# Second attention: statistics ahead of the loop, stacks of three slots, longer step distances, products in halves

### What is the reference?

```python
mu = jnp.mean(x, axis=-1, keepdims=True)
var = jnp.var(x, axis=-1, keepdims=True)
xn = (x - mu) / jnp.sqrt(var + 1e-05) * ln_g + ln_b
q = (xn @ Wq + bq).reshape(B, S, H, dh)
k = (xn @ Wk + bk).reshape(B, S, H, dh)
v = (xn @ Wv + bv).reshape(B, S, H, dh)
p = (pe @ Wp).reshape(S, H, dh)
content = jnp.einsum('bihd,bjhd->bhij', q + u_bias, k)
pos = jnp.einsum('bihd,jhd->bhij', q + v_bias, p)
pos = _relative_shift(pos)
attn = jax.nn.softmax((content + pos) * scale, axis=-1)
head = jnp.einsum('bhij,bjhd->bihd', attn, v).reshape(B, S, Dm)
return head @ Wo + bo
```

### What does the change do?

The statistics of all 32 row tiles are taken ahead of the loop (two tiles at step 0, thirty at step 4), where before each batch took its own. The stacks have three slots of 16 rows for each head and not four, which leaves out the product of the two low parts; six loads fill a stack and not eight. q of the position scores is split and stored ahead of q of the content scores. The probabilities have four buffers and not two, the turn of the probabilities comes at `LEAD + 4`, and the batch's products stand further behind their sources, each product in two halves a step apart.

```diff
-    SPLIT_T, PROJECT_Q, PROJECT_K, PROJECT_V = 3, 5, 7, 9
-    STORE_Q, STORE_QV, STORE_K = 10, 11, 13
+    SPLIT_T, PROJECT_Q, PROJECT_K, PROJECT_V = 3, 7, 10, 16
+    STORE_QV, STORE_Q, STORE_K = 11, 12, 14
     LOAD = 15
     PRE = LOAD + 6
     LEAD = PRE + 9
-    PV = LEAD + 5
-    TURN_O, PROJECT_O = 59, 61
-    LAG = 62
+    TURN = LEAD + 4
+    PV = LEAD + 7
+    TURN_O, PROJECT_O = 69, 77
+    LATE = TURN_O // H
+    LAG = 79
+    SLOTS = 3
+    LOADS = 2 * SLOTS
...
-        prob = [room.sb(f"prob{i}", [P, W]) for i in range(2)]
+        prob = [room.sb(f"prob{i}", [P, W]) for i in range(4)]
...
-        ao = room.sb("ao", [P, 2, C])
+        ao = [room.sb(f"ao{i}", [P, 2, C]) for i in range(2)]
...
+        norms = [(0, slice(0, 2)), (4, slice(2, NT))]
...
-            return v, hd // 2, slice(hd % 2 * R, hd % 2 * R + R)
+            return v, hd // 2, slice(hd % 2 * R, hd % 2 * R + SLOTS * DH)
...
-            par, slot = 1 - k // 4, 3 - k % 4
+            par, slot = 1 - k // SLOTS, SLOTS - 1 - k % SLOTS
...
-                if has(lag) and 0 <= (u - lag) % H < 8 // parts:
+                if has(lag) and 0 <= (u - lag) % H < LOADS // parts:
...
-                load("qv", s, u, has, LOAD, 4)
+                load("qv", s, u, has, LOAD, SLOTS)
...
                 if first(u, has, PROJECT_Q):
                     b = has.per(PROJECT_Q, H)
                     wait(pe, xl_ready, b + 1)
+                    wait(pe, a_taken, b - LATE + 1)
...
-                    columns("q").then_inc(q_summed, 1)
+                    columns("q", 0)
+                if first(u, has, PROJECT_Q + 1):
+                    columns("q", 1).then_inc(q_summed, 1)
...
                 if first(u, has, PROJECT_O):
-                    wait(pe, al_ready, has.per(PROJECT_O, H) + 1)
-                    tokens(aT, "o").then_inc(y_summed, 1)
+                    b = has.per(PROJECT_O, H)
+                    wait(pe, al_ready, b + 1)
+                    wait(pe, k_taken, min(b + LATE + 1, B) if isinstance(b, int) else b + LATE + 1)
+                    tokens(aT, "o", 0)
+                if first(u, has, PROJECT_O + 1):
+                    tokens(aT, "o", 1).then_inc(y_summed, 1)
...
-                if has(LEAD + 3):
-                    v, _, _ = item(u, LEAD + 3)
-                    wait(pe, exped, s - LEAD - 2)
-                    wait(pe, pT_done[v % 2], has.per(LEAD + 3, 2))
+                if has(TURN):
+                    v, _, _ = item(u, TURN)
+                    wait(pe, exped, s - TURN + 1)
+                    wait(pe, pT_done[v % 2], has.per(TURN, 2))
...
-                if first(u, has, 1):
-                    b = has.per(1, H)
-                    wait(act, var_ready, b + 1)
-                    wait(act, shift_ready, b)
-                    act.activation(root[:, :], var[:, :], ACT.Sqrt).then_inc(root_ready, 1)
+                for i, (at, tiles) in enumerate(norms):
+                    if isinstance(s, int) and s == at + 1:
+                        act.wait_ge(var_ready, i + 1)
+                        act.activation(root[:, tiles], var[:, tiles], ACT.Sqrt).then_inc(root_ready, 1)
...
-                if first(u, has, 0):
-                    b = has.per(0, H)
-                    wait(dve, xn_ready, b * 2)
-                    for t in range(2):
-                        dve.bn_stats(st[:, t, :], h[:, bass.ds(b * 2 + t, 1), :].rearrange("p o c -> p (o c)")).then_inc(st_done, 1)
...
+                for i, (at, tiles) in enumerate(norms):
+                    if isinstance(s, int) and s == at:
+                        for n in range(tiles.start, tiles.stop):
+                            dve.bn_stats(st[:, n, :], h[:, n, :]).then_inc(st_done, 1)
```

More of the change, by code:

```diff
@@ L1578, in attention1_stage @@
         identf = room.sb("identf", [P, P])
[L1579 to L1584, removed]
+        st = room.sb("st", [P, NT, 6])
+        mv = room.sb("mv", [P, NT, 2])
+        var = room.sb("var", [P, NT])
+        root = room.sb("root", [P, NT])
+        rstd = room.sb("rstd", [P, NT])
+        shift = room.sb("shift", [P, NT])
         blank = room.sb("blank", [P, 1])
@@ L1657, in _ @@
                     sp.dma_start(w[n][q][:, :, :], w_dram[i, q]).then_inc(w_loaded, 16)
-            for k in range(8):
+            for k in range(LOADS):
                 stack_load(sp, lambda q: p_dram[q], pstack, "p", k, p_loaded)
@@ L1692, in step @@
                                  pos_dram[v, T:T * (T + 1)].rearrange("(p n) -> p n", p=P)).then_inc(p_in[v % 8], 16)
+                if first(u, has, STORE_QV):
+                    b = held(sp, has.per(STORE_QV, H))
+                    done = held(sp, b * 2 + 1)
+                    wait(sp, q_split, done)
+                    store("qv", b)
                 if first(u, has, STORE_Q):
                     b = held(sp, has.per(STORE_Q, H))
-                    done = held(sp, b * 2 + 1)
+                    done = held(sp, b * 2 + 2)
                     wait(sp, q_split, done)
                     store("q", b)
[L1698 to L1702, removed]
                 if first(u, has, STORE_K):
@@ L1750, in step @@
                     pool.tensor_tensor(xT[1][:, :, :], x_full[:, :, :], xT[0][:, :, :], ALU.subtract).then_inc(xl_ready, 1)
-                if first(u, has, PROJECT_Q + 1):
-                    b = has.per(PROJECT_Q + 1, H)
+                if first(u, has, PROJECT_Q + 2):
+                    b = has.per(PROJECT_Q + 2, H)
                     wait(pool, q_taken, b + 1)
-                    for i, n in enumerate(("q", "qv")):
+                    for i, n in enumerate(("qv", "q")):
                         wait(pool, stored[n], b * 32)
@@ L1757, in step @@
                         wait(pool, q_split, b * 2 + i)
-                        pool.tensor_tensor(shifted[:, :, :], q_full[:, :, :], row_bias(i), ALU.add).then_inc(q_shifted, 1)
+                        pool.tensor_tensor(shifted[:, :, :], q_full[:, :, :], row_bias(1 - i), ALU.add).then_inc(q_shifted, 1)
                         wait(pool, q_shifted, b * 2 + i + 1)
@@ L1762, in step @@
                         pool.tensor_tensor(part[n][:, 1, :, :], shifted[:, :, :], part[n][:, 0, :, :], ALU.subtract).then_inc(q_split, 1)
-                if first(u, has, PROJECT_K + 1):
-                    b = has.per(PROJECT_K + 1, H)
+                if first(u, has, PROJECT_K + 2):
+                    b = has.per(PROJECT_K + 2, H)
                     wait(pool, k_taken, b + 1)
@@ L1790, in turn, with columns, tokens @@
                 return last
[L1792 to L1797, removed]
-                for t in range(2):
-                    last = matmul3(pe, job[:, t, :], lambda q, k: src[q][:, k, t * P:(t + 1) * P], lambda m, k: w[n][m][:, k, :])
-                return last
+            def columns(n, ck):
+                return matmul3(pe, job[:, ck, :], lambda q, k: w[n][q][:, k, ck * P:(ck + 1) * P], lambda m, k: xT[m][:, k, :])
+            def tokens(src, n, t):
+                return matmul3(pe, job[:, t, :], lambda q, k: src[q][:, k, t * P:(t + 1) * P], lambda m, k: w[n][m][:, k, :])
             def prepare(s, u, has):
@@ L1806, in prepare @@
                     wait(pe, v_taken, b)
-                    wait(pe, y_added, b - 3)
                     turn(xn).then_inc(x_turned, 1)
@@ L1811, in prepare @@
                     wait(pe, xl_ready, b + 1)
+                    wait(pe, a_taken, b - LATE + 1)
                     if isinstance(b, int) and b == 0:
                         pe.wait_ge(w_loaded, 128)
-                    columns("q").then_inc(q_summed, 1)
+                    columns("q", 0)
+                if first(u, has, PROJECT_Q + 1):
+                    columns("q", 1).then_inc(q_summed, 1)
                 if first(u, has, PROJECT_K):
                     wait(pe, q_taken, has.per(PROJECT_K, H) + 1)
-                    columns("k").then_inc(k_summed, 1)
+                    columns("k", 0)
+                if first(u, has, PROJECT_K + 1):
+                    columns("k", 1).then_inc(k_summed, 1)
                 if first(u, has, PROJECT_V):
-                    wait(pe, k_taken, has.per(PROJECT_V, H) + 1)
-                    tokens(xT, "v").then_inc(v_summed, 1)
+                    b = has.per(PROJECT_V, H)
+                    wait(pe, k_taken, b + 1)
+                    wait(pe, y_added, b - LATE + 1)
+                    tokens(xT, "v", 0)
+                if first(u, has, PROJECT_V + 1):
+                    tokens(xT, "v", 1).then_inc(v_summed, 1)
                 if first(u, has, TURN_O):
@@ L1823, in prepare @@
                     wait(pe, o_done, b * 2 + 2)
-                    wait(pe, v_taken, min(b + 4, B) if isinstance(b, int) else b + 4)
+                    wait(pe, x_taken, min(b + LATE + 1, B) if isinstance(b, int) else b + LATE + 1)
+                    wait(pe, v_taken, min(b + LATE, B) if isinstance(b, int) else b + LATE)
                     wait(pe, y_added, b)
```

(89 more changed lines are left out.)

### What did one profiled run look like?

One profiled execution on the slowest core, in us unless ns is written; L12 is line 12 of the kernel. 1 busy time (PEld: TensorE's weight loads), 2 busy tenths in 40 slices (PEclk: granted clock), 3 DMA queues, 4 the chain that ended last, 5 costly groups with the idle time before them and its releaser, 6 DMA issues. The chain is left out here.

```text
span 2696.7 us, 55736 instructions
## 1 busy us (share of the span) xinstructions
PE 2006.1 (74%) x16858; PEld 1507.0 (56%) x16858; DVE 1607.2 (60%) x6019; ACT 1376.8 (51%) x2616; POOL 1035.1 (38%) x747
## 2 busy tenths in 40 slices
PE   0005799962587776577877777659989999999999
PEld 0002355532346665344444444358878888888888
DVE  6988477766639997366666666585333333333346
ACT  0016599963466664376777677533233343433332
POOL 4001899975209997534433433024500000000054
PEclk9999599986697887688888889869999999999999
DMA  9913787740510000799999999501256666666633
GB/s 376 419 50 127 204 217 217 210 148 0 165 47 1 0 0 12 211 298 277 279 268 264 271 266 293 183 16 56 86 227 219 228 235 234 226 218 219 229 101 107
DMA packets 255666, 485.95 MB, mean 180 GB/s; under 512 B 30386, under 2 KB 135219, under 8 KB 242483
## 3 DMA queue, kind: packets, MB, share of 16 engines
q1 hardware_dynamic: 237874, 413.17, 48.5%
q0 software_dynamic: 17664, 71.32, 7.8%
HBM read 337.05 MB, written 147.32 MB: 180 GB/s over the span
## 5 line engine op out<-in xcount | busy, mean ns | idle before, releaser
L2377 POOL DMA_INDIRECT m_y<-m_y_sorted,m_slots x64 | 63.9, 998 | 668.8 <-issue 668.8
L2542 DVE SCALAR_TENSOR_TENSOR mb_full<-mb_u,mb_sg 128x512 f32<-128x512 f32 x152 | 105.3, 692 | 305.3 <-ACT mb_sg L2515 305.3
L1942 ACT ACTIVATE a_prob<-a_neg,a_nmax 128x256 f32<-128x256 f32 x512 | 233.3, 509 | 5.5 <-PE a_tp L1863 4.2
L512 PE MATMUL mb_g<-mb_xt,mb_wgu 128*128 128x256 f16 x1824 | 225.2, 274 | 8.1 <-DMA mb_wgu<-m_w_parts 5.5
L512 PE MATMUL mb_u<-mb_xt,mb_wgu 128*128 128x256 f16 x1824 | 224.5, 273 | 0.0
L869 ACT ACTIVATE a0a_prob<-a0a_neg,a0a_nmax 128x128 f32<-128x128 f32 (+1 forms) x512 | 202.4, 448 | 36.8 <-DVE a0a_nmax L928 20.3
L2025 DVE CUSTOM_DVE_ANT_0 a_neg<-a_sc,a_pos 128x256 f32<-128x256 f32 x512 | 191.9, 419 | 27.8 <-issue 25.7
L512 PE MATMUL mb_y<-mb_wdn,mb_act 128*128 128x256 f16 x1824 | 205.2, 273 | 0.0
L1863 PE MATMUL a_tp<-a_identf,a_prob 128*128 128x128 f32 x1024 | 183.5, 306 | 22.9 <-ACT a_prob L1942 22.7
L512 PEld LDWEIGHTS mb_g<-mb_xt,mb_wgu 128*128 128x128 f16 x1824 | 178.8, 98 | 29.6 <-issue 5.7
L512 PEld LDWEIGHTS mb_u<-mb_xt,mb_wgu 128*128 128x128 f16 x1824 | 178.8, 98 | 21.0
(11 more groups left out here) (384 smaller groups left out, 5013.4 us busy)
## 6 DMA issues: line engine op xcount, KB each, us to landing
mb_wgu<-m_w_parts SPq DMA_DIRECT2D x38, 2048.0 KB, 8.8
a_pos<-a_raw SPq DMA_DIRECT2D x256, 257.0 KB, 5.0
a_pos<-a_pos SPq DMA_DIRECT2D x256, 256.0 KB, 4.8
emb_ring<-in_table SPq DMA_DIRECT2D x58, 866.5 KB, 10.7
mb_wdn<-m_w_parts SPq DMA_DIRECT2D x38, 1024.0 KB, 5.7
a0a_raw<-in_m_w POOLq DMA_DIRECT2D x24, 1024.0 KB, 8.2
m_w_parts<-a0a_part POOLq DMA_DIRECT2D x24, 1024.0 KB, 5.4
m_x_sorted<-f0q_zero SPq DMA_DIRECT2D x1, 9728.0 KB, 31.0
```

Source lines behind the costliest of these rows:

```text
L512: last = pe.matmul(out, stationary(s, k), moving(m, k), start=j == 0, stop=j == len(pairs) - 1)
L1942: last = act.activation(prob[v % 2][:, t * T:(t + 1) * T], neg[v % 4][:, t * T:(t + 1) * T], ACT.Exp, bias=nmax[v % 4][:, t:t + 1], scale= ...
L2542: dve.scalar_tensor_tensor(full[j % 2][:, :, :], pu[j % 2][:, :, :], 1.0 / WSCALE, sg[j % 2][:, :, :], ALU.mult, ALU.mult).then_inc(a_done, 1)
```

### What were the times without the change?

| | |
|---|---|
| time before, median of 3 | 2690.85 us (2687.72 to 2692.44) |
| the profiled execution | 2698.37 us |
| its span | 2696.7 us |
| PE, DVE, ACT busy over the span | 74%, 60%, 51% |
| DMA | 485.95 MB, mean 180 GB/s |

### What happened to the run time?

The edit saved 2.8% of the run time.

The changed kernel takes 2614.41 us (median of 4, 2611.62 to 2617.80) against 2691.64 us (4 runs): ratio 0.9715, 95% interval 0.9697 to 0.9733, 77 us faster. The forecast was 2656 us with 2630 to 2680. The profiled execution has a span of 2610.6 us, before 2696.7 us; that of the kernel before took 2698.37 us, 7 us above its median, so differences between the two traces come out larger than the 77 us.

The account below looks back on a forecast made before the run. The prediction took DMA transfers to bound the second attention's loop: 2.9 us less a batch over some 15.5 batches, about 45 us gained, minus 10 given back, makes 35 us and 2656 us, range 2630 to 2680.

Parts of the forecast that it names:

- Transfers bound the loop, with small holes: Second attention's loop: DMA engines almost full, share 0.95 at 269 GB/s, so transfers set the pace at 39.3 us a batch.
- 290 GB/s as the rate within reach: Loop's DMA queues: expected near 290 GB/s, between 269 and 311; 10.4 MB a batch would then take 35.8 us.
- its own sum: Loop time a batch: 10.4 MB at 290 GB/s is 35.8 us; the forecast took 36.4, 2.9 us less a batch.
- 3.7% fewer bytes give 1.4 us a batch from the start: Stack loads: three slots drop 6 of 24 issues, 0.4 MB or 3.7%; by bytes alone 37.9 us a batch, before 39.3.
- ScalarE's stop for the variance and the tables: Once a batch ScalarE stands 2.9 us for the variance and loads tables, 1.3 us for square root; mostly taken away.
- TensorE's stand for GpSimd's split: Once a batch TensorE stands 2.3 us for GpSimd's split, ahead of output and score products; mostly taken away.
- more steps: Loop's items: with statistics ahead and halved products, more steps take most halts away, so queues run near 290 GB/s.
- Fill and drain, 10 us given back: Loop's ends: thirty tiles' statistics cost about 5 us at the start, batch 14's late output product about 5 at the end.

### Why was the prediction wrong?

The direction was right, but 77 us were gained where 35 were forecast. The main cause of the outcome is that the engines no longer stop each other in the heads' loop, and not that there is less to transfer: with the statistics ahead of the loop and the longer item distances alone, the loads left as they were, the kernel took 2623.5 us, 70 us less than before; with the three slots alone it took 2691.3 us, as before. Point by point:

**"Transfers bound the loop, with small holes": failed.** It was read from a DMA share of 0.95. With the three slots alone the main queue's share fell from 0.955 to 0.883 over 300 us, and the same 122 heads passed. Other rows had said so before the change: over the same 300 us ScalarE and VectorE waited 1.0 us for a transfer to free a raw buffer, while the sync queue waited 56 us for those engines. The right question was who waits for whom, not how full a queue looks. The Trainium skill says in "Perfetto Trace Analysis", section "Identifying the Most-Contended Engine", that occupancy misleads for the 16 DMA engines and that the utilization of the memory should be used instead. The trace agrees: the share of the main queue rose only from 0.955 to 0.989 while the rate rose from 274 to 312 GB/s.

**290 GB/s as the rate within reach: mis-sized, the term that made the number miss.** It was set between two windows of the kernel before, 269 and 311 GB/s. The changed kernel ran at 312 over 300 us, and the one with statistics and item distances alone at 321. The forecast's 10.4 MB a batch at 312 GB/s are 33.3 us, and 33.1 us a batch were measured. The forecast even took 36.4 us where its own sum gave 35.8. In the two profiled executions the loop's heads, first to last score, took 526.6 us and not 609.3: 82.7 us gained where 45 were forecast, 5.2 us a batch (82.7 over 16) against 2.9.

**3.7% fewer bytes give 1.4 us a batch from the start: wrong in place.** They give nothing while the engines set the pace. With all the other parts they are worth 26 us (2640.8 us with four slots against 2614.4), which is 1.7 us a batch. With the batch products as before they are worth some 17 us (2623.5 against 2607.0), 1.0 us a batch; these two kernels differ in the order of the stores and a second buffer for the output as well.

**ScalarE's stop for the variance and the tables: the right stop, half explained, and the largest single part.** The forecast named 2.9 us of waiting a batch and 1.3 us for each of two table loads. Statistics ahead alone gave 49 us, 3.1 us a batch. The Trainium skill gives 1283 ns for a load in "ScalarE: Activation LUTs", section "What ACT_TABLE_LOAD costs"; the trace has 1283 ns. The 2.9 us were a mean over unlike batches. The wait came at the five turns of the loop, every second batch, with 4.8 to 6.4 us, and not in between. With everything else of the change kept and the statistics back in the loop, the kernel lost 25 us, and its four halts of 6.2 to 6.8 us at the turns are 25.9 us together. Each halt of the kernel before begins with a stop of VectorE: 3.2 to 4.5 us at each turn, with nothing in the profile that released it and one packet of the instruction queue within it. In 300 us the five kernels with the statistics in the loop have 19 to 22 such packets of 8 KB, the six with them ahead at most 3. So the part seems to have gained by a loop whose instructions needn't be loaded again, beside the table loads and the statistics' place in VectorE's order. The forecast knew nothing of it, and how the 49 us fall to the three wasn't measured.

**TensorE's stand for GpSimd's split: helpful alone, not needed with the rest.** Later, halved products with four slots, the statistics in the loop and the item distances as before gave 33 us. That kernel also had four probability buffers and not two. In the kernel before, no exponential shows a wait for its buffer between 1300 and 1600 us, so they are unlikely to be the source, but nothing ran with the buffers alone. With statistics and item distances in place, putting the products back as they were cost nothing: 2607.0 us against 2614.4, with TensorE waiting 16.5 of 300 us for the split of the turned rows. With four slots the later products, with their order of the stores and their buffers, even cost 17 us (2640.8 against 2623.5).

**Missed altogether: the ring of the items.** TensorE turned the probabilities and ScalarE or VectorE copied them in one and the same step, so that each waited for the other. ScalarE waited 60.8 of 300 us for that turn, the longest of its waits. Four buffers, a later turn, a copy one step behind it and a later product with v, alone, gave 41 us. Of this the forecast had only "more steps", as something that lets the queues run fuller.

**Fill and drain, 10 us given back: too dear.** The fill kept its length (43.2 us before, 42.8 after), though VectorE takes thirty more tiles of statistics in it (9.9 us of `bn_stats`, 2.0 us more for the aggregates): in the kernel before it stood 16.6 us there, up to the first product with v. The drain grew 2.1 us and not 5.

The parts don't add: alone they give 49, 41, 33 and 2 us, together 77. Two of them work on the same wait: ScalarE's 60.8 us for the turned probabilities are gone with the item distances alone and 9.6 us with the later products alone; with the statistics ahead alone 61.1 us stay. With statistics and item distances together the engines wait for transfers, 74.6 of 300 us for the raw buffers against 1.0 in the kernel before, and there fewer bytes help.

What stays open: why the later products cost 17 us at four slots. The sync queue stands for stores that GpSimd had not made yet, 19.9 of 300 us in the changed kernel and 12.6 with four slots, and not where the products are as before; a kernel with late products and stores put off further wasn't run. A rival is TensorE's clock: with four slots its mean granted value over the 300 us was 0.94 with the later products and 0.99 without. It can be a cause or a mark of the denser work; over all runs it rises with the speed only roughly (0.89 in the kernel before, 0.95 in the changed one). Whether the halving, the distance, the order of the stores or the buffers make the 33 us wasn't told apart either.

### What carries over to other kernels?

Before taking a queue that is 95% busy for the limit, see whether the engines wait for it: here the copies waited 1.0 of 300 us for a buffer to be sent off, and fewer bytes brought nothing. In a pipeline where each engine keeps its own program order, look for a rare job (here once in 16 items) that stands ahead of the frequent ones, and for producer and consumer in the same step; take the first out of the loop and set the second a step apart with a buffer more. List the halts one by one with their times: a mean of 2.9 us a batch hid that they came with the turn of the loop alone. Undo each part once the whole is in: the later products with their buffers were worth 33 us alone and less than nothing with the rest.

### What did the runs show of the hardware?

The busy share of the DMA engines isn't a measure of bytes. By the main queue's share and the packets of the same 300 us, a packet took 81 ns in the kernel before (0.955 x 16 x 300 us / 56,728), 77 ns with the three slots alone (0.883, 54,794 packets) and 74 ns in the changed kernel (0.989, 64,105) and with statistics and item distances alone (1.02, 66,211), with nearly the same mean size (1446 to 1461 bytes). So a share of 0.955 left more room than 4.5%, as the packets themselves grew about a tenth shorter, and the share can pass 1.0. What makes packets dearer in the slower kernels no run showed.

A loop seems to load instructions again at each turn when its body holds more of them. With the statistics in the loop body the instruction queue moved 19 to 22 packets of 8 KB in 300 us; with them ahead of the loop it moved 0 to 3. In the kernel before, each of VectorE's five stops at a turn of the loop (3.2 to 4.5 us) holds the start of one such packet, and where the loop is first entered ScalarE waited 1.1 us for the variance and not 4.8 to 6.4. Whose instructions they are, and that the stop is the wait for them, is read from the coincidence and not isolated.
